# Recurrence states written straight into their store; protein products 128 wide from channel planes

### What does this kernel compute?

```python
# x: (1, 256, 64, 128); protein_pair: (1, 256, 256, 64), given, used as it is
def _L1_conv_ref(z, protein_pair, compound_pair, ...):
    z = layernorm(z, ln_w, ln_b)
    ab = sigmoid(z @ gate_w + gate_b) * (z @ lin_w + lin_b) * z_mask     # 64 channels
    block1 = einsum('bikc,bkjc->bijc', protein_pair, ab)                 # the protein products
    block2 = einsum('bikc,bjkc->bijc', ab, compound_pair)
    return g * (layernorm(block1 + block2, lnc_w, lnc_b) @ as_w + as_b) * z_mask

def _L1_ffn_ref(x, U_i, V_i, b_i, ...):                                  # the recurrence
    def step(carry, xs):
        h, c = carry
        i_t = sigmoid(xi_t + h @ V_i)
        g_t = tanh(xg_t + h @ V_c)
        o_t = sigmoid(xo_t + h @ V_o)
        c_new = h * c + i_t * g_t
        h_new = o_t * tanh(c_new)
        return (h_new, c_new), h_new
    # scanned over the tokens
```

### Which lines change?

In the protein products GpSimd and ScalarE in turns copy four channels of the chunk into contiguous planes (a ring of four sets); TensorE takes its weights from the planes. Each product is issued 128 columns wide (its own channel and the next one of ab), except the last of each eight; the second half of the result is overwritten by the next channel's product. The next load of a chunk waits for the copies instead of the products.

In the recurrence VectorE writes h straight into the store of states, in the warm pass too, and the readers (TensorE and VectorE) take it from there, at an address that depends on the step. GpSimd has no part in it any more. The first eight steps are peeled off the loops of TensorE and VectorE, TensorE gets an increment of a semaphore behind each wait for h, the last states are copied to a buffer of their own, and ScalarE does one small Sigmoid ahead of the warm pass.

```diff
@@ protein_sums
+            plane = Carve(chip.small)(4, C // 16, P)
+            spread = [Flow(chip, f"spread{k}") for k in range(2)]
+            used = Flow(chip, "used", 4)
...
         def product(pe, q, c):
             kc = q % ICS
+            if raw_pairs and c % 8 < 7:
+
+                return pe.matmul(chip.banks[:, 4 + c // 8 % 4, c % 8 * NC_:(c % 8 + 2) * NC_], plane[:, c // 4 % 4, c % 4, :],
+                                 chip.ab[:, kc * NC_:(kc + 1) * NC_, 0, c:c + 2].rearrange("p j c -> p c j"), start=True, stop=True)
             return pe.matmul(chip.banks[:, 4 + c // 8 % 4, c % 8 * NC_:(c % 8 + 1) * NC_],
-                             buffer(q)[:, :, c] if raw_pairs else by_channel(q)[:, c, :], chip.ab[:, kc * NC_:(kc + 1) * NC_, 0, c], start=True, stop=True)
+                             plane[:, c // 4 % 4, c % 4, :] if raw_pairs else by_channel(q)[:, c, :], chip.ab[:, kc * NC_:(kc + 1) * NC_, 0, c], start=True, stop=True)
...
+        def spread_planes(eng, k):
+
+            with eng.Fori(0, ICS) as ic:
+                for kc in range(ICS):
+                    eng.wait_ge(pp_in[kc], (ic + 1) * (16 * P // ROWS))
+                    eng.sem_inc(paced[k], 1)
+                    for c4 in range(k, C // 4, 2):
+                        used.free(eng, (ic * 2 + kc) * 16 + c4)
+                        eng.sem_inc(paced[k], 1)
+                        to, raw = plane[:, c4 % 4, :, :], buffer(kc)[:, :, c4 * 4:c4 * 4 + 4].rearrange("p i c -> p c i")
+                        spread[k].done(eng.copy(to, raw) if k == 0 else eng.tensor_copy(to, raw))
...
                     for q in range(1, quarters):
-                        blocked.free(sp, q * 8 + 7)
+                        if q >= ICS:
+                            for k in range(2):
+                                spread[k].ready(sp, (q - 1) * 8 - 1)
                         load_chunk(sp, pp, ppv, q // ICS, q % ICS, pp_in[q % 2])
...
                         for kc in range(ICS):
-                            pe.wait_ge(pp_in[kc], (ic + 1) * (16 * P // ROWS))
                             for c in range(C):
                                 if c % 8 == 0:
                                     summed.free(pe, (ic * 2 + kc) * 8 + c // 8)
+                                    pe.sem_inc(paced_pe, 1)
+                                if c % 4 == 0:
+                                    spread[c // 4 % 2].ready(pe, (ic * 2 + kc) * 8 + c // 8)
                                 last = product(pe, kc, c)
-                                if c % 8 == 7:
-                                    blocked.done(last)
+                                if c % 4 == 3:
+                                    used.done(last)
@@ class Pass
+    def first_steps_last(self, eng, stage):
+
+        for step in range(UNROLL):
+            stage(step, step % 2)
+        with eng.Fori(1, STEPS // UNROLL - 1) as i:
+            for u in range(UNROLL):
+                stage(i * UNROLL + u, u % 2)
+        for step in range(STEPS - UNROLL, STEPS):
+            stage(step, step % 2)
...
-        def finish(k, par, s):
-
-            self.stepped.ready(pe, base_h + (k * HALVES + s))
+        def finish(step, par, s):
+
+            self.stepped.ready(pe, base_h + (step * HALVES + s))
+            pe.sem_inc(cell.paced_pe, 1)
             if s > 0:
-                self.read.ready(pe, base + (k * HALVES + (s - 1)))
+                self.read.ready(pe, base + (step * HALVES + (s - 1)))
                 pe.sem_inc(cell.paced_pe, 1)
             for g in range(len(GATES)):
-                last = pe.matmul(cell.sums(par, g)[:, s, :], cell.v_w[:, g, :], cell.h[:, 1 - par, s, :], start=False,
+                last = pe.matmul(cell.sums(par, g)[:, s, :], cell.v_w[:, g, :], cell.state(step, s), start=False,
                                  stop=True, skip_group_check=True)
...
-            dve.tensor_tensor(cell.hc[:, s, :], cell.h[:, 1 - par, s, :], cell.c[:, s, :], ALU.mult).then_inc(self.links, 1)
...
+            dve.tensor_tensor(cell.hc[:, s, :], cell.state(step, s), cell.c[:, s, :], ALU.mult).then_inc(self.links, 1)
...
                 self.bounded.ready(dve, n)
-                if self.stores:
-                    self.saved.free(dve, n)
-                    dve.sem_inc(cell.paced, 1)
-                self.stepped.done(dve.tensor_tensor(cell.h[:, par, s, :], o, cell.g[:, s, :], ALU.mult))
...
+                self.stepped.done(dve.tensor_tensor(cell.state(step + 1, s), o, cell.g[:, s, :], ALU.mult))
...
-    def gpsimd(self, pool, base, base_h):
-        cell = self.cell
-        if not self.stores:
-            return
-
-        def stage(k, step, par):
-            for s in range(HALVES):
-                self.stepped.ready(pool, base_h + (k * HALVES + (s + HALVES)))
-                self.saved.done(pool.tensor_copy(cell.hs[:, bass.ds(step + s * STEPS, 1), :].rearrange("p a n -> p (a n)"),
-                                                 cell.h[:, par, s, :]))
-        self.each_step(pool, stage)
@@ class Cell
+    def state(self, step, s):
+
+        if isinstance(step, int) and step == 0:
+            return self.start[:, 0, s * P:(s + 1) * P]
+        return self.hs[:, bass.ds(step + (s * STEPS - 1), 1), :].rearrange("p a n -> p (a n)")
@@ recur, block.scalar
+                act.wait_ge(zeroed, 1)
+                act.activation(cell.idle, cell.ones, ACT.Sigmoid)
                 warm.scalar(act, 0)
```

More of the change, by code:

```diff
@@ L26 @@
 CHUNK_TOL = 2.0 ** -18
-WARM = 64
 def engine_loop(eng, total, unroll, stages, peel=0):
@@ L770, in protein_sums @@
             pp_in = [chunk_in, chip.sem("pp_in1")]
+            plane = Carve(chip.small)(4, C // 16, P)
+            spread = [Flow(chip, f"spread{k}") for k in range(2)]
+            used = Flow(chip, "used", 4)
+            paced = [chip.sem(f"paced_{k}") for k in ("scalar", "gpsimd")]
         else:
@@ L776, in protein_sums @@
         blocked = Flow(chip, "blocked", 16)
+        paced_pe = chip.sem("paced_tensor")
         summed = Flow(chip, "summed", 4)
@@ L791, in product @@
             kc = q % ICS
+            if raw_pairs and c % 8 < 7:
+                return pe.matmul(chip.banks[:, 4 + c // 8 % 4, c % 8 * NC_:(c % 8 + 2) * NC_], plane[:, c // 4 % 4, c % 4, :],
+                                 chip.ab[:, kc * NC_:(kc + 1) * NC_, 0, c:c + 2].rearrange("p j c -> p c j"), start=True, stop=True)
             return pe.matmul(chip.banks[:, 4 + c // 8 % 4, c % 8 * NC_:(c % 8 + 1) * NC_],
-                             buffer(q)[:, :, c] if raw_pairs else by_channel(q)[:, c, :], chip.ab[:, kc * NC_:(kc + 1) * NC_, 0, c], start=True, stop=True)
+                             plane[:, c // 4 % 4, c % 4, :] if raw_pairs else by_channel(q)[:, c, :], chip.ab[:, kc * NC_:(kc + 1) * NC_, 0, c], start=True, stop=True)
         def accumulate(dve, ic, n, c8):
             sums = chip.ab[:, bass.ds(ic * NC_, NC_), 1, c8 * 8:(c8 + 1) * 8]
-            blocked.ready(dve, n)
+            if raw_pairs:
+                used.ready(dve, n * 2 + 1)
+            else:
+                blocked.ready(dve, n)
             summed.done(dve.tensor_tensor(sums, chip.bank(4 + c8 % 4).rearrange("p (c j) -> p j c", c=8), sums, ALU.add))
+        def spread_planes(eng, k):
[8 more added lines that the diff above has]
+                        spread[k].done(eng.copy(to, raw) if k == 0 else eng.tensor_copy(to, raw))
         with nc.Block() as block:
@@ L817, in _ @@
             def _(pool):
-                if not raw_pairs:
+                if raw_pairs:
+                    spread_planes(pool, 1)
+                else:
                     stream.norm.open_pool(pool)
@@ L849, in _ @@
                 if raw_pairs:
+                    spread_planes(act, 0)
                     return
@@ L859, in _ @@
             def _(pe):
-                blocked.open(pe)
                 if raw_pairs:
+                    used.open(pe)
                     with pe.Fori(0, ICS) as ic:
                         for kc in range(ICS):
-                            pe.wait_ge(pp_in[kc], (ic + 1) * (16 * P // ROWS))
                             for c in range(C):
@@ L867, in _ @@
                                     summed.free(pe, (ic * 2 + kc) * 8 + c // 8)
+                                    pe.sem_inc(paced_pe, 1)
+                                if c % 4 == 0:
+                                    spread[c // 4 % 2].ready(pe, (ic * 2 + kc) * 8 + c // 8)
                                 last = product(pe, kc, c)
-                                if c % 8 == 7:
-                                    blocked.done(last)
+                                if c % 4 == 3:
+                                    used.done(last)
                     return
+                blocked.open(pe)
                 stream.norm.open_pe(pe)
@@ L1609, with __init__ @@
 class Pass:
-    def __init__(self, cell, tag, first, stores):
-        self.cell, self.first, self.stores = cell, first, stores
-        self.steps = STEPS - first
```

(92 more changed lines are left out.)

### What did one profiled run look like?

The page is one execution under the profiler, slowest core; times in us unless marked ns, Lnnn a source line. Parts: engine busy times, 40 slices in busy tenths (PEclk is TensorE's granted clock), DMA queues, the critical chain, the costliest instruction groups (busy, mean ns, idle before and its releaser), DMA issues. The chain is left out here.

```text
span 2328.1 us, 48246 instructions
## 1 busy us (share of the span) xinstructions
PE 1808.2 (78%) x11055; PEld 1567.1 (67%) x11055; DVE 1446.3 (62%) x5958; ACT 1287.2 (55%) x3325; POOL 1153.0 (50%) x1812
## 2 busy tenths in 40 slices
PE   6967789866655420999999994766995669999996
PEld 5956688855433320999999993545993448887884
DVE  6965899968787512343433432994117977777776
ACT  5765989945666520665655652543005666665554
POOL 5856777720677775455555554885006630001220
PEclk9988999985565555999999997787557669999998
DMA  4022444421221414222222222547842100000003
GB/s 150 0 74 65 123 123 120 123 73 37 73 84 62 133 53 96 75 73 77 79 72 77 74 68 77 185 168 122 145 72 89 55 10 0 0 0 1 0 0 146
DMA packets 247360, 177.72 MB, mean 76 GB/s; under 512 B 93191, under 2 KB 213317, under 8 KB 247244
## 3 DMA queue, kind: packets, MB, share of 16 engines
q1 hardware_dynamic: 229836, 142.55, 23.0%
q0 software_dynamic: 17408, 33.87, 4.6%
HBM read 123.61 MB, written 54.82 MB: 77 GB/s over the span
## 5 line engine op out<-in xcount | busy, mean ns | idle before, releaser
L1534 POOL DMA_INDIRECT choices<-y,rows x288 | 286.1, 993 | 225.7 <-ACT y L1564 155.5
L1207 POOL DMA_INDIRECT sorted_tokens<-work x256 | 250.3, 978 | 158.7 <-DVE work L1318 81.2
L1597 PEld LDWEIGHTS banks<-w,hidden 128*128 128x128 f32 x2304 | 268.1, 192 | 5.5
L1597 PE MATMUL banks<-w,hidden 128*128 128x128 f32 x2304 | 268.5, 275 | 0.0
L377 PE MATMUL banks<-ident,small 128*128 128x128 f32 x640 | 122.3, 310 | 172.2 <-ACT small L364 129.3
L1647 PEld LDWEIGHTS banks<-small 128*128 128x128 f32 x1536 | 193.1, 192 | 63.1 <-issue 31.9
L1647 PE MATMUL banks<-small 128*128 128x128 f32 x1536 | 225.6, 283 | 11.8 <-ACT small L1681 8.0
L377 PEld LDWEIGHTS banks<-ident,small 128*128 128x128 f32 x640 | 75.6, 155 | 202.8 <-ACT small L364 119.6
L1728 POOL COPY work_again<-small 128x128 f32 x128 | 37.9, 296 | 351.4 <-DVE small L1711 351.4
L1638 PE MATMUL banks<-ab_tiles,small 128*128 (+1 forms) x768 | 210.3, 384 | 1.2 <-DVE small L1911 1.2
L1564 ACT ACTIVATE y<-y,rows 128x128 f32<-128x128 f32 x288 | 92.2, 391 | 196.3 <-DVE y L1518 196.3
(11 more groups left out here) (264 smaller groups left out, 4660.5 us busy)
## 6 DMA issues: line engine op xcount, KB each, us to landing
small<-L_conv_protein_pair SPq DMA_DIRECT2D x128, 256.0 KB
rows<-sorted_tokens SPq DMA_DIRECT2D x72, 260.0 KB, 2.7
work_again<-choices SPq DMA_DIRECT2D x32, 512.0 KB, 3.6
work_again<-L_conv_protein_pair SPq DMA_DIRECT2D x32, 512.0 KB, 7.5
x_tiles<-x SPq DMA_DIRECT2D x32, 256.0 KB, 3.5
work<-x SPq DMA_DIRECT2D x32, 256.0 KB, 2.7
after_mixture<-x_tiles SPq DMA_DIRECT2D x32, 256.0 KB, 2.2
work_again<-after_mixture SPq DMA_DIRECT2D x32, 256.0 KB, 2.6
```

What stands on the lines that cost most here:

```text
L1207: pool.indirect_dma_start(out=self.sorted, out_offset=bass.IndirectOffsetOnAxis(ap=where[:, u % 4, t, k:k + 1], axis=0), in_=rows[:, u % 4 ...
L1534: pool.indirect_dma_start(out=self.out, out_offset=bass.IndirectOffsetOnAxis(ap=rows[:, u, t, E + 1:ROW].bitcast(U32), axis=0), in_=y[:, u ...
L1597: last = pe.matmul(out[:, t * P:(t + 1) * P], hidden[:, u % 2, h, t * P:(t + 1) * P], w2[:, u % 2, h * P:(h + 1) * P], start=h == 0 and t ...
```

### How fast was the old version?

| what | us |
| --- | --- |
| median of 3 runs (2328.52 to 2331.01) | 2330.7 |
| the profiled execution's own time | 2329.81 |
| its span | 2328.1 |
| TensorE busy (share of the span) | 1808.2 (78%) |
| VectorE busy | 1446.3 (62%) |
| ScalarE busy | 1287.2 (55%) |
| GpSimd busy | 1153.0 (50%) |

### Did it help?

The kernel now needs 0.94% more time.

The changed kernel takes 2354.77 us (median of 10), the kernel before 2337.04 us beside it (median of 10): a ratio of 1.0094, 95% interval 1.0071 to 1.0117. By the medians it is slower by 18 us, by the ratio and by the spans of the two traces (2328.1 and 2350.5) by 22; 20 us less had been forecast, and the time lies above the range of 2284 to 2345. Ratios compare the fast executions; one of the ten executions of the kernel with both engines' steps written out took 6089 us at a granted clock of 0.39 and is not in its ratio.

The account below looks back on a forecast made before the run. The prediction took TensorE to bound the protein products, then the DMA after the change, and a chain of engine waits the recurrence. Savings of 18 us and net 2 us made 20 us less, 2311 us, range 2284 to 2345.

Parts of the forecast that it names:

- The clock: Second layer's protein products: products 128 columns wide were to lift TensorE's granted clock from 0.50 to near its upper level.
- The cost of a wide record: Second layer's protein products: 139 ns for each of 512 records, about 71 us of products against 111.2 us before.
- The bound by the DMA: Protein stage: chunk loads of 24 us each at 176 GB/s set the stage at 93 us, 18 us less.
- The savings in the recurrence: Recurrence: early Sigmoid drops eight table loads (10 us), direct store of h drops a VectorE wait (10 us).
- The price of the addresses: Recurrence: register addresses of h and TensorE's added increment cost 0.14 us a step, 18 us over 128 steps.
- The rival that was named: Protein products: clock stays low, 512 records take 142 us instead of 111, about 2360 us; chance of slower overall 0.20.

### Why was the prediction wrong?

The forecast was 20 us less. The kernel is slower, at a ratio of 1.0094 (interval 1.0071 to 1.0117), about 22 us. The main cause of the measured outcome: h is read and written at addresses that the sequencers of TensorE and VectorE compute from a register in every step, inside the chain from h to h. With all steps of both engines written out, so that these addresses are constants (with them the address of x and the values waited for), while the store, the waits and the increments stay, the recurrence takes 355.7 us instead of 391.5, and the kernel has a ratio of 0.9936 to the one before, interval 0.9913 to 0.996. With TensorE's address of h alone made constant, in the loop, the recurrence took 373.6 us.

**The clock.** Forecast: products 128 wide lift TensorE's clock from 0.50. Right: it was 0.98 to 1.00 throughout, and with the same planes but 64-wide products it fell back to 0.50, with TensorE busy 20.00 of 20 us in both cases. The Trainium skill ("TensorE: Matmul & The Clock Gate", section "Loop structure matters more than you think") says that back-to-back matmuls stay warm and gaps make them cold; by that rule the narrow products, which have no gap, would have kept the upper clock. They didn't, and the measurement decides: here the level went with the width.

**The cost of a wide record, the first step that failed.** Forecast: 139 ns, taken from 128-wide products of another stage, so 71 us of products and a stage bound by the DMA at 93 us, 18 us less than before. Measured: 202 ns a record and 105.5 us, 5 us less, with TensorE still the bound. The rate came from products whose moving operand lies in a row; these ones read ab at a stride of 512 bytes. With the wide products reading neighbouring columns instead (the wrong operand, for its timing alone), a record took 112 ns and the stage 77 us. The bound by the DMA was mis-sized as well: 24 us a chunk came from 176 GB/s, the mean of 20 us in which the DMA stood still for a part, while it moved about 218 GB/s when it loaded, or 19 us a chunk; so a stage of 77 us was possible. The Trainium skill ("Advanced Engine Details and Errata", section "SBUF Cachelines") says that reads which go to a different 16-byte line at each access pay a penalty; the trace agrees, with 202 against 112 ns. On the whole time this half of the change did nothing measurable: alone it had a ratio of 0.9996 (0.9973 to 1.0019).

**The savings in the recurrence.** Forecast: eight table loads and a wait of VectorE in the main pass go, 20 us. The loads went (one of 1.28 us instead of eight), and in the steps with constant addresses VectorE waited 0.17 us ahead of h instead of 0.32. Those steps took 2.73 us in the warm pass and 2.72 in the main pass, against means of 2.86 and 2.87 us before: the mechanism was right. With all steps written out 11.5 of the 20 us came out (355.7 us against 367.2).

**The price of the addresses, the step that turned the sign.** Forecast: 0.14 us a step for the addresses and the new increment, 18 us in all, an estimate from the 0.15 us that a wait with an increment cost VectorE. Measured: 2.73 us a step with constant addresses, 3.13 in the loop. Against the 2.67 us of the warm pass before, that is 0.46 us in each of 96 looped steps, 44 us, and 0.06 us in 32 peeled ones, 2 us. So the term was 46 us, not 18; less the 20 us of savings this gives +26, and the traces show +24.3. What it is made of came out by taking it away piece by piece: 3.13 us a step in the changed kernel, 2.95 with TensorE's address of h alone constant, 2.89 with all of TensorE's steps written out, 2.76 with VectorE's written out as well. From the end of h to TensorE's next weight load passed 0.54 us in the slower of the two halves, 0.36 with the address of h constant and 0.27 with the steps written out; VectorE's wait ahead of h grew from 0.17 to 0.30 us. These two, 0.27 and 0.13 us, make the 0.40 us between the steps of 2.73 and 3.13 us.

So the step that failed is the price put on the addresses: it was taken from another kind of operation on one engine, and the runs showed 0.18 us for TensorE's address of h, 0.06 for its other registers and 0.13 for VectorE. The queue's own rows do not show this price: the register operation of the address lasts 32 to 60 ns, but it starts only behind the h and behind the increment, and there is time without a row around it. What fills that time is not shown. The increment itself is most likely the other 0.06 us, the part that stays when the steps are written out: its row of 0.05 us lies between h and the weight load. No run took it out alone, and so it is also open whether the addresses would be as dear without it.

**The rival that was named.** The clock would stay low and the stage take 142 us, for a time of about 2360 us. That is near the time measured, but by a cause that did not occur.

The other differences between the two traces, +2.6 us ahead of the protein stage and +2.9 us behind the last h, lie in code that the change hardly touches. The part behind the last h took 42.5 us with TensorE's steps written out and 43.3 with both engines', against 42.6 before and 45.5 in the changed kernel; why is open. The part ahead of the protein stage hardly differs in code, and in the traces of the other kernels it took 1639 to 1649 us.

### What carries over to other kernels?

In a recurrence, count an address from a register as work on the critical path of each engine that uses it behind its wait: here it cost more than the wait that it replaced (the copy had been off the path), and two fixed buffers, or steps written out, avoid it. When a transfer rate is read from a window, look first whether the DMA was at work in all of it. When a rate is taken over from another stage, compare the layout of the moving operand as well as its width: at a stride of 512 bytes 128 float32 columns took 202 ns a record, in a row 112.

### What did the runs show of the hardware?

- A TensorE that is busy without a gap can be at the lower clock level: 64-wide float32 products with a weight load each ran at 0.50 for some 100 us, from planes as from the strided chunk, and the clock fell from 1.00 to 0.50 when they began. 128-wide ones without a gap held 0.98 to 1.00.
- Contiguous weights alone gave almost nothing at that clock: 208 ns a record against 213.
- 128 steps cost 391.5 us in loops (but for their first and last eight) and 355.7 us written out, with the same work on the data: instructions without data, on the sequencers, made a tenth of the stage.
- The same loops without an address of h from a register cost almost nothing: 2.67 us a step in the loop and 2.65 written out, in the kernel before.
- The DMA moved 218 GB/s even while TensorE read its weights from the loaded buffer at a stride (window 1670 to 1675 us before).
